# Both attentions of a two-layer block on eight cores: values and row sums by blocks of keys for all heads, and a release for each bank

## The chip, the cores and the metric

One Trainium2 chip, all eight cores. Each core computes one of the eight sequences (2048 tokens, width 1024) from end to end with its own copy of the weights; the cores do not exchange data. The metric is the device time of the slowest core in microseconds.

## The reference

Two layers, each with attention and a feed-forward part on a normalised input, added to the residual. Layer 0 has causal attention with 16 heads of width 64 and a dense feed-forward with ternary weights; layer 1 has full attention, whose heads are projected to rank 32, and a mixture of 8 experts, two per token.

```python
att = einsum('bhqd,bhkd->bhqk', q, k) * D_HEAD ** -0.5        # layer 0
att = att + (1 - tril(ones(T, T))) * -1e9
y = einsum('bhqk,bhkd->bhqd', softmax(att), v)

zq, zk, zv = q @ V, k @ V, v @ V                               # layer 1, rank 32
att = einsum('bhqr,bhkr->bhqk', zq, zk) / sqrt(32)
y = einsum('bhqk,bhkr->bhqr', softmax(att), zv) @ U.T
```

The change touches only how `softmax(att)` times the values is brought about.

## The kernel before

The stages follow one another: projections, `attention` (layer 0), output projection, feed-forward, layer 1's projections, `attention_and_routing`, the experts, the final combination. Within an attention, scores are made transposed: a block is 128 keys (partitions) by 512 queries (columns). An **entry** is such a block of one head. An **item** is a set of heads and 512 queries: two heads in layer 0 (8 sets x 4 query blocks = 32 items; query block `qi` sees `4*qi` full key blocks and four diagonal ones), four heads in layer 1 (16 items of 64 entries).

Entries are put into **groups** of up to three banks of PSUM, two of which alternate (banks 0 to 2 and 3 to 5, or 3 to 4). TensorE writes the scores of a group (line 452, line 1139), with each head in its own strip of the array's rows (64 or 32 rows). ScalarE takes the exponential of the whole group in one instruction and writes it as bf16 to a slot of `p` in SBUF (line 490, line 1224). Some groups later (`lag`: three in layer 0, two in layer 1) TensorE multiplies the slot with the values into one bank and with ones into a second (banks 6 and 7, or 5 and 6; line 470, line 1154), each head in its own strip of the array's columns; the second bank thus holds the row sums. In layer 0 a full group has three entries in the order of key block and head (heads 0, 1, 0, then 1, 0, 1), and a diagonal group is the four shrinking diagonal blocks of one head (512, 384, 256 and 128 columns), which VectorE masks first (lines 500 and 501). In layer 1 groups of three and two entries alternate.

When an item's last group is through, `finish` on VectorE copies the bank of the values, then the bank of the sums (lines 508 and 509, 1234 and 1235), takes the reciprocal and multiplies. The first values of the next item wait for both copies. The exponential of group n waits until the values of the group that used its slot are done (5 slots in layer 0, 4 in layer 1).

The order on each engine is written out: at step n TensorE issues the scores of group n, the values of group n - lag, and in layer 1 whatever `when` plans for that step: output projections, transposes, router logits and ranks of the 512 tokens whose heads are done. Those steps wait for VectorE's part of the one before. VectorE runs the same order: finish, then mask in layer 0; finish, then the planned steps in layer 1. In the layer-0 stage SyncE's DMAs fill the experts' input with zeros, in layer 1 their output; GpSimd prefetches the experts' first weights at the start of the layer-1 stage and later scatters the tokens.

Of the kernel before, what the change touches and what calls it, by code (L numbers as in the profile page):

```python
# [9 lines left out]
BF16 = mybir.dt.bfloat16  # L10
# [376 lines left out]
def attention(k, q, kk, v, y, P, causal, scale, zero, weights=(), prefetch=None):  # L387
# [4 lines left out]
    w = 128 // P  # L392
# [3 lines left out]
    if causal:  # L396
        for i, (g, qi) in enumerate(items):
            full = [(i, j, kc, 0) for kc in range(4 * qi) for j in range(P)]
            for a in range(0, len(full), 3):
                groups.append([(e, b * 512) for b, e in enumerate(full[a:a + 3])])  # L400
                width.append(512 * len(groups[-1]))
                diag.append(False)
            for j in range(P):
                groups.append([((i, j, 4 * qi + d, d), o) for d, o in ((0, 0), (1, 512), (3, 896), (2, 1024))])
                width.append(1280)
                diag.append(True)
    else:
        every = [(i, j, kc, 0) for i in range(len(items)) for kc in range(KC) for j in range(P)]
        for a in range(0, len(every), 3):
            groups.append([(e, b * 512) for b, e in enumerate(every[a:a + 3])])  # L410
            width.append(512 * len(groups[-1]))
            diag.append(False)
    ng = len(groups)
    lag = 3 if causal else 2
    nr = lag + 2
    segs = [sorted({e[0] for e, o in gr}) for gr in groups]
    nseg = [sum(len(s) for s in segs[:n]) for n in range(ng + 1)]
    ndiag = [sum(diag[:n]) for n in range(ng + 1)]
    last = {i: n for n in range(ng) for i in segs[n]}
    final = {e[:2]: e for gr in groups for e, o in gr}  # L420
    seen = set()
    with k.sbuf("at_p", [128, nr * 1536], BF16) as p, k.sbuf("at_raw", [128, 1024], F32) as raw, \
# [12 lines left out]
        @block.gpsimd  # L435
        def _(g):
            g.memset(zrow[:, :], 0.0).then_inc(zr, 1)
            for dst, src in weights:
                g.dma_start(out=dst.rearrange("p (c n) -> p c n", c=DC),
                            in_=src.rearrange("(c p) n -> p c n", p=128)).then_inc(k.cast_landed, 16)  # L440
                k.casts += 1
            if prefetch is not None:
                prefetch(g)

        @block.tensor
        def _(pe):
# [10 lines left out]
            def values(n):  # L457
                pe.wait_ge(ex, n + 1)
                if diag[n]:
                    pe.wait_ge(msk, ndiag[n + 1])  # L460
                for i in segs[n]:
                    part = [x for x in groups[n] if x[0][0] == i]
                    g, qi = items[i]
                    if i >= 1 and i not in {x[0] for x in seen}:
                        pe.wait_ge(cp, 2 * i)
                    for bank, ones in ((6, False), (7, True)):
                        started = set(seen)
                        for (i_, j, kc, d), o in part:
                            lhs = k.onesb[:, 0:w] if ones else v[:, kc * H * w + (g * P + j) * w:kc * H * w + (g * P + j) * w + w]
                            m = pe.matmul(k.bank(bank)[j * w:j * w + w, 128 * d:512], lhs,  # L470
                                          p[:, (n % nr) * 1536 + o:(n % nr) * 1536 + o + 512 - 128 * d],
                                          start=(i, j) not in started,
                                          stop=final[i, j] == (i, j, kc, d))
                            started.add((i, j))
                    seen.update(started)
                    m.then_inc(av, 1)

            for n in range(ng + lag):
                if n < ng:
                    scores(n)  # L480
                if n >= lag:
                    values(n - lag)

        @block.scalar
        def _(s):
            for n in range(ng):
                s.wait_ge(sc, n + 1)
                if n >= nr:
                    s.wait_ge(av, nseg[n - nr + 1])
# [4 lines left out]
        def _(vec):  # L494
# [79 lines left out]
def l0_attention(k, x_in, x_out, W, xg, w1, w2):  # L574
    with contextlib.ExitStack() as es:
# [4 lines left out]
        attention(k, q, kk, v, xln, 2, True, float(HD) ** -0.5, xg, weights=((wo, W["Wo"]),))  # L580
# [429 lines left out]
def attention_and_routing(k, zq, zk, zv, woz, bo, x_in, x_mid, router_w, ring, prefetch, ye, xg, pidx, cwt, ntile):  # L1010
# [15 lines left out]
    groups, width = [], []  # L1026
    for a in range(0, len(every), 5):
        for part in (every[a:a + 3], every[a + 3:a + 5]):
            if part:
                groups.append([(e, b * 512) for b, e in enumerate(part)])  # L1030
                width.append(512 * len(part))
    ng = len(groups)
    start = lambda n: n % 2 * 1536
    segs = [sorted({x[0][0] for x in gr}) for gr in groups]
    nseg = [sum(len(x) for x in segs[:n]) for n in range(ng + 1)]
    last = {i: n for n in range(ng) for i in segs[n]}
# [29 lines left out]
    with contextlib.ExitStack() as es:  # L1066
        sb = lambda name, shape, dt: es.enter_context(k.sbuf(name, shape, dt))
        p, y = sb("ar_p", [128, nr * 1536], BF16), sb("ar_y", [128, 2 * 4 * 512], BF16)
# [64 lines left out]
        def _(pe):  # L1133
            def scores(n):
                if n >= 2:
                    pe.wait_ge(ex, n - 1)
                for (i, j, kc), o in groups[n]:
# [786 lines left out]
```

## Time and profile before

| | us |
|---|---|
| runs | 4071.57, 4060.03, 4436.96 (median 4071.57) |
| profiled execution | 4056.07 |
| its span on the slowest core (core 5) | 4054.5 |
| layer-0 attention stage in that span | 217 to 594 |
| layer-1 attention and routing stage | 1464 to about 2130 |

Engine names in the rows: PE is TensorE's matmuls, PEld its weight loads, DVE is VectorE, ACT ScalarE, POOL GpSimd, SP SyncE. `L470` is line 470. Times are microseconds unless marked ns. A name as `at_p<-ps` is output and input; `ps` is PSUM. A bracket or a second column of idle time says how long the engine stood before the instructions and what ended that. Matmuls are pipelined and their ends are modelled, so the distance between starts tells more than a duration.

### The profile page before, as it was taken

How to read it: one execution, taken by the hardware profiler on the slowest of the kernel's cores; microseconds unless marked ns; L12 is line 12 of the kernel's file. 1: busy time of each engine (PE TensorE's matmuls, PEld its weight loads, DVE VectorE, ACT ScalarE, POOL GpSimd, SP SyncE). 2: the span in 40 equal slices, each digit the busy share in tenths (PEclk: the TensorE clock that was granted, in tenths of full speed). 3: DMA queues.
4: the chain of work that ended last, by engine and by line, in shares of the span. 5: the costliest groups of instructions: out<-in, count | busy, mean ns of one | idle time of the engine just before them, and what ended most of it. 6: DMA issues, size and time to landing. Idle time of an engine off the chain costs nothing. (4 is left out here: it accounts for less than half of the span.)

```text
span 4054.5 us, 50888 instructions; the slowest of 8 cores (3874.4 to 4054.5 us)
## 1 busy us (share of the span) xinstructions
PE 3336.1 (82%) x19220; PEld 1575.9 (39%) x19220; DVE 1097.7 (27%) x1683; ACT 1326.7 (33%) x1505; POOL 254.9 (6%) x295
## 2 busy tenths in 40 slices
PE   6988887789994688788875998669999999899940
PEld 3433333444442322222323444536645745344430
DVE  4445554931003512232331111102211201121004
ACT  2467652621220359678651111111110211111000
POOL 0000000000000000000001111100000101000013
PEclk9999988999996799788786999789999999899975
DMA  8992007731008259201116899994436869954497
GB/s 187 272 285 87 1 17 247 244 101 63 32 34 97 83 69 323 108 27 37 42 42 114 139 145 163 164 175 68 72 68 111 122 113 166 155 80 72 74 154 251
DMA packets 327093, 486.96 MB, mean 120 GB/s; under 512 B 27360, under 2 KB 232928, under 8 KB 326752
## 3 DMA queue, kind: packets, MB, share of 16 engines
q0 software_dynamic: 216624, 234.93, 38.7%
q1 hardware_dynamic: 110128, 247.54, 18.9%
q8 instruction: 208, 3.41, 0.3%
q14 instruction: 133, 1.09, 0.1%
HBM read 582.32 MB, written 118.23 MB: 173 GB/s over the span
## 5 line engine op out<-in xcount | busy, mean ns | idle before, releaser
L1548 PE MATMUL ps<-ex_xT,m_ring 128*128 128x384 bf16 (+3 forms) x6144 | 1025.0, 333 | 136.6 <-DMA m_ring<-L_ffn_w_up 68.6
L1548 PEld LDWEIGHTS ps<-ex_xT,m_ring 128*128 128x128 bf16 x6144 | 602.3, 102 | 559.9 <-issue 172.7
L1591 PE MATMUL ps<-m_ring,ex_h 128*128 128x512 bf16 x2240 | 501.7, 387 | 44.4 <-DMA m_ring<-L_ffn_w_down 37.6
L1224 ACT ACTIVATE ar_p<-ps 128x1536 bf16<-128x1536 f32 (+1 forms) x410 | 481.1, 1269 | 134.9 <-PE ps L1139 120.1
L1664 DVE TENSOR_TENSOR ex_h<-ps,ex_h 128x384 bf16<-128x384 f32 (+3 forms) x384 | 209.8, 547 | 984.2 <-ACT ex_h L1633 984.1
L1633 ACT ACTIVATE ex_h<-ps 128x384 bf16<-128x384 f32 (+3 forms) x384 | 184.9, 482 | 832.2 <-PE ps L1548 831.9
L1591 PEld LDWEIGHTS ps<-m_ring,ex_h 128*128 128x128 bf16 x2240 | 221.6, 100 | 321.4 <-issue 69.6
L490 ACT ACTIVATE at_p<-ps 128x1536 bf16<-128x1536 f32 (+3 forms) x200 | 263.7, 1331 | 109.5 <-PE ps L452 107.3
L1139 PE MATMUL ps<-b_zq,b_zk 32*128 32x512 bf16 x1024 | 186.8, 441 | 71.3 <-ACT ar_p L1224 64.1
L803 PE MATMUL ps<-f_xln,f_w1t 128*128 128x512 bf16 x1024 | 233.7, 386 | 5.1 <-ACT f_h L848 3.7
L817 PE MATMUL ps<-f_w2t,f_h 128*128 128x512 bf16 x1024 | 230.6, 384 | 0.0
L1154 PE MATMUL ps<-ar_p,b_zv 128*32 128x512 bf16 x1024 | 191.1, 450 | 21.7 <-DVE ar_raw L1235 21.2
L1678 DVE CAST ex_y<-ps 128x512 bf16<-128x512 f32 x70 | 48.4, 692 | 564.1 <-PE ps L1591 537.1
L1154 PE MATMUL ps<-ar_p,onesb 128*32 128x512 bf16 x1024 | 189.2, 445 | 0.0
L1633 ACT ACT_TABLE_LOAD x16 | 20.5, 1283 | 491.9 <-PE ps L1548 491.9
L470 PE MATMUL ps<-at_p,a_v 128*64 128x512 bf16 (+3 forms) x640 | 133.2, 375 | 42.0 <-DVE at_raw L509 41.2
L848 ACT ACTIVATE f_h<-ps,f_b 128x512 bf16<-128x512 f32 x128 | 87.8, 687 | 230.6 <-PE ps L803 230.3
L470 PE MATMUL ps<-at_p,onesb 128*64 128x512 bf16 (+3 forms) x640 | 155.8, 363 | 0.0
L1139 PEld LDWEIGHTS ps<-b_zq,b_zk 32*128 32x128 bf16 x1024 | 45.8, 93 | 269.1 <-issue 268.8
L803 PEld LDWEIGHTS ps<-f_xln,f_w1t 128*128 128x128 bf16 x1024 | 99.9, 99 | 122.8 <-issue 14.4
L817 PEld LDWEIGHTS ps<-f_w2t,f_h 128*128 128x128 bf16 x1024 | 99.0, 99 | 122.1 <-issue 10.7
L452 PE MATMUL ps<-a_q,a_k 64*128 64x512 bf16 (+3 forms) x640 | 129.5, 363 | 5.3 <-ACT at_p L490 2.7
(221 smaller groups left out, 2601.8 us busy)
## 6 DMA issues: line engine op xcount, KB each, us to landing
m_ring<-L_ffn_w_gate POOLq DMA_DIRECT2D x64, 1024.0 KB, 26.4
m_ring<-L_ffn_w_up POOLq DMA_DIRECT2D x64, 1024.0 KB, 33.7
m_ring<-L_ffn_w_down POOLq DMA_DIRECT2D x64, 1024.0 KB, 28.4
fp_in<-L_ffn_W SPq DMA_DIRECT2D x64, 512.0 KB, 6.0
xg<-at_zrow SPq DMA_DIRECT2D x16, 2048.0 KB, 22.5
f_in<-L_ffn_W SPq DMA_DIRECT2D x64, 512.0 KB, 4.8
ye<-ar_zrow SPq DMA_DIRECT2D x16, 2048.0 KB, 19.7
ex_xs<-xg SPq DMA_DIRECT2D x11, 1024.0 KB, 13.8
```

Source lines behind the costliest of these rows:

```text
L452: m = pe.matmul(k.psum[:, (n % 2) * 1536 + o:(n % 2) * 1536 + o + 512 - 128 * d], kk[j * w:j * w + w, g * T + kc * 128:g * T + kc * 128 + ...
L470: m = pe.matmul(k.bank(bank)[j * w:j * w + w, 128 * d:512], lhs, p[:, (n % nr) * 1536 + o:(n % nr) * 1536 + o + 512 - 128 * d], start=(i, ...
L490: s.activation(p[:, (n % nr) * 1536:(n % nr) * 1536 + width[n]], k.psum[:, (n % 2) * 1536:(n % 2) * 1536 + width[n]], AF.Exp, scale=scale) ...
L803: m = pe.matmul(k.bank(i % 2), w1t[:, dc * FF + fc * 128:dc * FF + fc * 128 + 128], xv[:, c % 2, dc, :], start=dc == 0, stop=dc == DC - 1)
L817: pe.matmul(k.bank(2 + n % 4), h[:, fc * 512 + t * 128:fc * 512 + t * 128 + 128], w2t[:, fc * D + hf * 512:fc * D + hf * 512 + 512], start ...
L1139: m = pe.matmul(k.psum[:, start(n) + o:start(n) + o + 512], zk[j * w:j * w + w, g * T + kc * 128:g * T + kc * 128 + 128], zq[j * w:j * w + ...
L1154: m = pe.matmul(k.bank(bank)[j * w:j * w + w, :], lhs, p[:, (n % nr) * 1536 + o:(n % nr) * 1536 + o + 512], start=kc == 0, stop=kc == KC - 1)
L1224: s.activation(p[:, (n % nr) * 1536:(n % nr) * 1536 + width[n]], k.psum[:, start(n):start(n) + width[n]], AF.Exp, scale=scale).then_inc(ex, 1)
L1548: m = pe.matmul(k.bank(2 * (i % 3) + half, w), weight_slot(ring, s)[:, dc * 512 + f % 4 * 128:dc * 512 + f % 4 * 128 + 128], xT[:, dc * CA ...
L1591: m = pe.matmul(k.bank(3 * dh + t % 3), h[:, fc * CAP + t * 128:fc * CAP + t * 128 + 128], weight_slot(ring, s0 + fc // 8)[:, (fc % 8) * 5 ...
L1633: s.activation(h[:, fc * CAP + o:fc * CAP + o + w], k.bank(2 * (i % 3), w), AF.Silu).then_inc(sil[e], 1)
L1664: v.tensor_mul(ht, k.bank(2 * (i % 3) + 1, w), ht).then_inc(hdn[e], 1)
```

## The change

Layer 0 (`attention`): the general arguments go (it is called in one way only), the lag becomes two groups and the slots six. Groups of the exponentials are as before; beside them there are **batches** for the values: two successive full groups of an item, or its two diagonal groups. A batch's entries are sorted by key block and head, so that the two heads alternate, and its matmuls are issued two steps after its last group. Layer 1: `p` becomes a ring of 20 slots of one entry; values and sums are issued for a whole key block (four entries, all four heads) at the step, two behind, in whose group the block's last entry lies. In both, the first values of an item wait for the first copy of the previous item alone, and the first sums for the second. VectorE's order in layer 0 is now mask, then finish.

```diff
-    groups, width, diag = [], [], []
...
-    lag = 3 if causal else 2
-    nr = lag + 2
+    P, w, lag, nr, scale = 2, 64, 2, 6, float(HD) ** -0.5
...
+        batches += [range(n, min(n + 2, n1)) for n in range(n0, n1, 2)] + [range(n1, n1 + 2)]
+    batch_of = {n: b for b, ns in enumerate(batches) for n in ns}
+    due = {ns[-1] + lag: b for b, ns in enumerate(batches)}
...
-            def values(n):
-                pe.wait_ge(ex, n + 1)
...
-                    if i >= 1 and i not in {x[0] for x in seen}:
-                        pe.wait_ge(cp, 2 * i)
+            def values(b):
+                pe.wait_ge(ex, batches[b][-1] + 1)
+                if diag[batches[b][-1]]:
+                    pe.wait_ge(msk, ndiag[batches[b][-1] + 1])
+                part = [(e, n % nr * 1536 + o) for n in batches[b] for e, o in groups[n]]
+                part.sort(key=lambda a: (a[0][2], a[0][1]))
+                i = part[0][0][0]
+                g, qi = items[i]
+                for bank, ones in ((6, False), (7, True)):
+                    if i >= 1 and part[0][0][2] == 0:
+                        pe.wait_ge(cp, 2 * i - (not ones))
+                    for (i_, j, kc, d), o in part:
...
+                m.then_inc(av, 1)
             for n in range(ng + lag):
                 if n < ng:
                     scores(n)
-                if n >= lag:
-                    values(n - lag)
+                if n in due:
+                    values(due[n])
...
                 if n >= nr:
-                    s.wait_ge(av, nseg[n - nr + 1])
+                    s.wait_ge(av, batch_of[n - nr] + 1)
...
             for n in range(ng + lag):
-                if n >= lag:
-                    for a, i in enumerate(segs[n - lag]):
-                        if last[i] == n - lag:
-                            finish(i, nseg[n - lag] + a + 1)
                 if n < ng and diag[n]:
                     mask(n)
+                if n in due and diag[batches[due[n]][-1]]:
+                    finish(groups[batches[due[n]][-1]][0][0][0], due[n] + 1)
...
-    P, w, lag, nr, scale = 4, 32, 2, 4, float(R) ** -0.5
+    P, w, lag, slots, scale = 4, 32, 2, 20, float(R) ** -0.5
...
-            def values(n):
-                pe.wait_ge(ex, n + 1)
...
+            def values(b):
+                i, kc = divmod(b, KC)
+                g, qi = items[i]
+                pe.wait_ge(ex, group_of[4 * b + 3] + 1)
+                for bank, ones in ((5, False), (6, True)):
+                    if i >= 1 and kc == 0:
+                        pe.wait_ge(cp, 2 * i - (not ones))
+                    for j in range(P):
...
                 if lag <= n < end:
-                    values(n - lag)
+                    for a in groups[n - lag]:
+                        if a % P == P - 1:
+                            values(a // P)
...
-                    if n >= nr:
-                        s.wait_ge(av, nseg[n - nr + 1])
+                    if groups[n][-1] >= slots:
+                        s.wait_ge(av, (groups[n][-1] - slots) // P + 1)
```

## Rows read from the trace of the kernel before

**Rows 1.** Busy time by stretch, layer-0 attention; the first line names the columns
```profile
core 5: us, PE busy (x) PEld busy (x) DVE busy (x) ACT busy (x) POOL busy (x), PEclk, DMA share, GB/s
217.00:594.40 377.40, 332.33 (x1920) 130.50 (x1920) 196.23 (x253) 264.94 (x201) 1.70 (x2) 0.94 0.31 95
```

**Rows 2.** Groups by line and form, layer-0 attention: count, busy us, mean ns, idle before
```profile
L490 ACT ACTIVATE at_p<-ps 128x1536 bf16<-128x1536 f32 x120 | 172.5, 1450 | 45.6 <-PE ps L452 43.7
...
L490 ACT ACTIVATE at_p<-ps 128x1280 bf16<-128x1280 f32 x64 | 79.1, 1237 | 54.5 <-PE ps L452 54.3
...
L500 DVE TENSOR_TENSOR at_p<-at_p,stair 128x384 bf16<-128x384 bf16 x64 | 22.9, 358 | 96.2 <-ACT at_p L490 96.0
```

**Rows 3.** Waits, layer-0 attention: us in total, times, longest
```profile
PE ps L470 <- DVE at_raw L509: 41.2, 31, 2.2
```

**Rows 4.** Timeline of PE in layer 0: start us, us, instructions, count, idle before
```profile
395.66 0.60 PE L452 MATMUL ps<-a_q,a_k 64*128 64x512 bf16 x3
396.19 0.62 PE L470 MATMUL ps<-at_p,a_v 128*64 128x512 bf16 x3
...
397.18 0.71 PE L452 MATMUL ps<-a_q,a_k 64*128 64x512 bf16 x4
...
402.06 0.71 PE L452 MATMUL ps<-a_q,a_k 64*128 64x512 bf16 x4
...
403.91 0.60 PE L452 MATMUL ps<-a_q,a_k 64*128 64x512 bf16 x3
```

**Rows 5.** Timeline of DVE: first copies of four finishes (items 1, 3, 0, 1)
```profile
423.31 0.69 DVE L508 COPY at_raw<-ps 128x512 f32<-128x512 f32 x1 [5.30 <-PE ps L470]
...
453.74 0.69 DVE L508 COPY at_raw<-ps 128x512 f32<-128x512 f32 x1 [1.13 <-PE ps L470]
...
459.39 0.69 DVE L508 COPY at_raw<-ps 128x512 f32<-128x512 f32 x1
...
471.13 0.69 DVE L508 COPY at_raw<-ps 128x512 f32<-128x512 f32 x1 [5.26 <-PE ps L470]
```

**Rows 6.** Busy time by stretch in the layer-1 stage, columns as in rows 1
```profile
1466.00:1600.00 134.00, 109.68 (x801) 25.74 (x804) 21.34 (x16) 124.35 (x109) 6.43 (x8) 0.90 1.04 240
1600.00:1630.00 30.00, 26.15 (x193) 6.83 (x190) 11.92 (x20) 26.01 (x23) 0.00 (x0) 0.96 1.04 360
1630.00:1650.00 20.00, 13.45 (x68) 3.02 (x65) 12.59 (x15) 9.96 (x9) 0.00 (x0) 0.59 0.50 197
1650.00:1690.00 40.00, 38.20 (x240) 17.06 (x238) 6.89 (x13) 24.53 (x21) 0.00 (x0) 0.71 0.12 41
1690.00:1735.00 45.00, 33.12 (x222) 7.07 (x221) 13.34 (x35) 33.15 (x29) 8.00 (x8) 0.73 0.12 47
1735.00:2060.00 325.00, 272.30 (x1799) 80.54 (x1796) 94.82 (x168) 243.29 (x209) 15.70 (x16) 0.80 0.11 40
2060.00:2092.00 32.00, 26.68 (x193) 6.08 (x191) 5.33 (x4) 28.78 (x26) 0.00 (x0) 0.88 0.00 1
```

**Rows 7.** Timeline of PE in layer 1 after an item's start, clock 1.00
```profile
1564.24 0.38 PE L1154 MATMUL ps<-ar_p,b_zv 128*32 128x512 bf16 x1 [1.61 <-DVE ar_raw L1235]
...
1564.76 0.39 PE L1139 MATMUL ps<-b_zq,b_zk 32*128 32x512 bf16 x2
...
1565.62 0.39 PE L1139 MATMUL ps<-b_zq,b_zk 32*128 32x512 bf16 x3
...
1566.49 0.39 PE L1139 MATMUL ps<-b_zq,b_zk 32*128 32x512 bf16 x2
```

**Rows 8.** Timeline of ACT in layer 1: a chain of exponentials without a pause
```profile
1480.59 20.45 ACT L1224 ACTIVATE ar_p<-ps 128x1536 bf16<-128x1536 f32 x18 [0.49 <-PE ps L1139]
```

**Rows 9.** Timeline of PE in layer 1 at the lower clock, one pair of groups
```profile
1629.73 0.61 PE L1139 MATMUL ps<-b_zq,b_zk 32*128 32x512 bf16 x3 [3.45 <-ACT ar_p L1224]
...
1632.76 0.61 PE L1139 MATMUL ps<-b_zq,b_zk 32*128 32x512 bf16 x3
```

**Rows 10.** Busy time of ten us at the start of the layer-1 stage, and of ten later
```profile
1470.00:1480.00 10.00, 10.00 (x52) 1.52 (x48) 0.00 (x0) 8.31 (x7) 2.43 (x3) 0.50 1.04 135
...
1570.00:1580.00 10.00, 8.26 (x69) 2.16 (x69) 0.00 (x0) 10.00 (x10) 0.00 (x0) 1.00 1.05 345
```

More of the change, by code:

```diff
@@ L384, in _, with attention @@
                     vec.reduce_sum(k.absum[:, i:i + 1], staged(a), axis=AX.X, apply_absolute_value=True).then_inc(sumv, 1)
-def attention(k, q, kk, v, y, P, causal, scale, zero, weights=(), prefetch=None):
+def attention(k, q, kk, v, y, zero, weights=()):
     nc = k.nc
-    w = 128 // P
+    P, w, lag, nr, scale = 2, 64, 2, 6, float(HD) ** -0.5
     sc, ex, msk, av, cp, rc, zr = k.sems("at_scores", "at_exp", "at_mask", "at_av", "at_copied", "at_recip", "at_zero")
     items = [(g, qi) for g in range(H // P) for qi in range(4)]
-    groups, width, diag = [], [], []
[L396 to L410, printed above, removed]
@@ L411, in attention @@
+    groups, width, diag, batches = [], [], [], []
+    for i, (g, qi) in enumerate(items):
+        full = [(i, j, kc, 0) for kc in range(4 * qi) for j in range(P)]
+        n0 = len(groups)
+        for a in range(0, len(full), 3):
+            groups.append([(e, b * 512) for b, e in enumerate(full[a:a + 3])])
             width.append(512 * len(groups[-1]))
             diag.append(False)
+        n1 = len(groups)
+        for j in range(P):
+            groups.append([((i, j, 4 * qi + d, d), o) for d, o in ((0, 0), (1, 512), (3, 896), (2, 1024))])
+            width.append(1280)
+            diag.append(True)
+        batches += [range(n, min(n + 2, n1)) for n in range(n0, n1, 2)] + [range(n1, n1 + 2)]
@@ L455, in scores @@
                 m.then_inc(sc, 1)
-            def values(n):
-                pe.wait_ge(ex, n + 1)
[L459 to L463, printed above, removed]
-                    if i >= 1 and i not in {x[0] for x in seen}:
-                        pe.wait_ge(cp, 2 * i)
[L466 to L476, printed above, removed]
+            def values(b):
[10 more added lines that the diff above has]
+                    for (i_, j, kc, d), o in part:
+                        lhs = k.onesb[:, 0:w] if ones else v[:, kc * D + (g * P + j) * w:kc * D + (g * P + j) * w + w]
+                        m = pe.matmul(k.bank(bank)[j * w:j * w + w, 128 * d:512], lhs, p[:, o:o + 512 - 128 * d],
+                                      start=kc == 0, stop=kc == 4 * qi + 3)
+                m.then_inc(av, 1)
             for n in range(ng + lag):
@@ L1022, in attention_and_routing @@
     ld, st = (ld0, ld1, ld2, ld3), (st0, st1, st2, st3)
-    P, w, lag, nr, scale = 4, 32, 2, 4, float(R) ** -0.5
+    P, w, lag, slots, scale = 4, 32, 2, 20, float(R) ** -0.5
     items = [(g, qi) for qi in range(4) for g in range(4)]
     every = [(i, j, kc) for i in range(16) for kc in range(KC) for j in range(P)]
[L1026 to L1032, printed above, removed]
+    first = [a + b for a in range(0, len(every), 5) for b in (0, 3) if a + b < len(every)]
+    ng = len(first)
+    groups = [range(a, b) for a, b in zip(first, first[1:] + [len(every)])]
+    group_of = {a: n for n in range(ng) for a in groups[n]}
     start = lambda n: n % 2 * 1536
-    segs = [sorted({x[0][0] for x in gr}) for gr in groups]
-    nseg = [sum(len(x) for x in segs[:n]) for n in range(ng + 1)]
-    last = {i: n for n in range(ng) for i in segs[n]}
+    slot = lambda a, n=1: p[:, a % slots * 512:a % slots * 512 + n * 512]
+    last = [group_of[64 * i + 63] for i in range(16)]
     end = ng + lag
@@ L1136, in scores @@
                     pe.wait_ge(ex, n - 1)
[L1137 removed]
+                for b, a in enumerate(groups[n]):
+                    i, j, kc = every[a]
                     g, qi = items[i]
[L1139 removed]
+                    m = pe.matmul(k.psum[:, start(n) + b * 512:start(n) + b * 512 + 512],
                                   zk[j * w:j * w + w, g * T + kc * 128:g * T + kc * 128 + 128],
@@ L1341, in _ @@
             for n in range(end + 1):
-                if lag <= n < end:
-                    for a, i in enumerate(segs[n - lag]):
-                        if last[i] == n - lag:
-                            finish(i, nseg[n - lag] + a + 1)
+                if n - lag in last:
+                    finish(last.index(n - lag))
                 for kind, *arg in when.get(n, ()):
```

37 lines of the change are left out of this document (11 added, 26 removed).

## The prediction, made before the result was known

> **What bounds the kernel now.** First the busy time by stretch. Both attention stages are bound neither by DMA nor by one engine alone: in the layer-0 stage ScalarE (ACT) is busy 265 of 377 us and TensorE (PE) 332 [rows 1]; in the layer-1 stage ACT is 93% busy over the first four items, which carry no routing work, and 74% from 1735 to 2060 us [rows 6]. The floor of both stages is the exponentials on ACT, and the question in each stretch is what keeps ACT waiting.
>
> Layer 0 first. An undisturbed full step on PE (scores of one group, values and sums of another) runs from 395.66 to 397.18: 1.52 us, just above the 1.45 us of the exponential that it feeds [rows 2, 4]. A 512-column pass at the upper clock level takes 512/2.4 GHz = 0.213 us, so the step is six passes (1.28) and 0.24 of changing between scores and values. Six, because three entries of two heads (0, 1, 0) take two passes in each of scores, values and sums: two heads use different halves of the array and run side by side, the third entry has to follow the first. A diagonal step, where a group is four blocks of one head, runs from 402.06 to 403.91: 1.85 us against 1.24 us of ACT [rows 2, 4]; its 1280 columns go through three times one after the other (3 x 0.533 + 0.25). At each new item PE also waits for both copies of the previous item's banks, 41 us over 31 items [rows 3]. The DVE rows show the period of one head pair: finishes at 423.31, 453.74, 459.39, 471.13 [rows 5]: item 1 to item 3 takes 30.43, item 3 to item 0 takes 5.65 (finishes back to back, VectorE sets it), item 0 to item 1 takes 11.74; the sum is 47.8.
>
> Layer 1. With the clock at its upper level ACT needs 20.45 us for 18 groups, 1.136 a group or 2.27 a pair (five entries) [rows 8], while a free-running PE step takes 0.87 (1565.62 to 1566.49), 1.74 a pair [rows 7]: ACT is the bound there already. At the lower level (1.2 GHz) PE needs 3.03 a pair (1629.73 to 1632.76) [rows 9] and is the bound. The difference per step, 0.645, is three passes of 0.213: again three passes and about 0.22 of switching. So the loss in this stage is the stretches at the lower clock, the wait at each new item (1.61 us on DVE's second copy [rows 7]) and the routing steps.
>
> **The change, part by part.**
>
> *Values by key blocks, layer 1.* Scores stay: 8 groups (20 entries, four pairs) are 8 passes. Values and sums now come as five blocks of all four heads, 5 x 2 passes if four column strips run side by side as three do now (a step with three entries is no longer than one with two [rows 7]), with five switches of 0.22. Full clock: 18 x 0.213 + 1.1 = 4.95, or 1.24 a pair; lower level: 18 x 0.427 + 1.1 = 8.8, or 2.2 a pair, for the first time under ACT's 2.27. Four strips are not in the trace; the bounds are one pass (as three) and two passes, which give 1.24 and 1.77 a pair; I take one pass, since the nearest row shows no cost for the third strip.
>
> *What that is worth, by the ACT idle of each stretch* [rows 6]. 1466 to 1600: idle 9.7, all of it lower clock and new items; I keep 1.5, gain 8. 1600 to 1630 (projections): idle 4.0; a projection is five passes (1.07), so a pair with one falls from 2.8 (1.74 + 1.07) to 2.3, ACT's pace; gain 3. 1630 to 1650: idle 10.0; PE sits behind VectorE's normalisation, which the change leaves; gain 2 for the shorter item wait. 1650 to 1690 (transposes and logits between the groups, mean clock 0.71): idle 15.5. PE is the bound; ten pairs save 10 x 0.48 at the upper and 10 x 0.83 at the lower level, so 5 to 8, and up to 13 if the clock then stays up; I take 8. 1690 to 1735: idle 11.9, much of it waits outside PE's work; gain 3. The chunk gains 16 of 41 us idle. The two later chunks (1735 to 2060, idle 82) in the same proportion: 32. The tail (idle 3.2): 2. Together 58, and back-to-back exponentials save a little more; I take 60, bounds 30 and 80.
>
> *Values by key blocks, layer 0.* Two full groups now make one batch: scores 4 passes, values and sums 6 passes instead of 8, one switch instead of two: 10 x 0.213 + 0.24 = 2.37 for two groups, 1.19 each, under ACT. Chained, ACT's group is shorter than the row's single one: 1.136 for 1280 columns on average [rows 8] against 1.237 alone, so 1.35 for 1536. The order is now a light step (scores only) and a heavy one, with 0.3 us of slack for PE in two groups (2.70 - 2.37). Bounds are ACT's own 1.35 and the present 1.52 a group; I take 1.39, near ACT's own because of that slack. A diagonal pair has two heads of equal widths side by side: 4 x 0.533 + 0.25 = 2.4 for two groups, 1.2 each, instead of 1.85.
>
> *Each bank released by its own copy; order on VectorE.* The next item's values wait for the first copy alone (0.69 us less [rows 5]), and the sums' wait for the second lies behind the values' passes. Since a batch of full groups is due two steps after its last group, the copies of interior items are done before they are asked for: that wait goes to nothing, hidden by two steps of 1.39; without this cover it is some 0.7 us an item. What is late next is the finish chain around the short item 0. On DVE mask now stands ahead of finish: the finish of item 3 waits for the mask of item 0's second group, about 1 us later than its values; behind it are queued only the next finish and masks.
>
> *One head pair after.* Item 3 to item 0: 5.65, finishes back to back as now. Item 0 to item 1: item 0's finish (5.65), then the two masks of item 1 (0.36 for the first instruction [rows 2], with the second some 0.6 each as an estimate), then its diagonal values (1.3) and latency: 8.3. Item 1 to 2: five groups of 1536, a small one, two diagonal: 5 x 1.39 + 0.55 + 2.4 = 9.9. Item 2 to 3: 8 x 1.39 + 2.4 + 1 (mask first) = 14.5. Sum 38.4. The gap at the short items will still let the clock fall there; PE's part of that chain then costs up to 2.5 more. I take 40. The stage's present mean is 377.4/8 = 47.2 [rows 1], so the gain is 8 x 7.2 = 58; bounds 45 (41.5 a pair) and 70.
>
> *p's slots.* Layer 0 six slots with a lag of two, layer 1 twenty slots of one entry: the exponential of group n waits for values that PE issued at least three steps earlier; cost nothing, hidden by those steps (one step, 1.1 to 1.4 us, if that were wrong). No DMA is added, moved or queued behind another; GpSimd and SyncE are not touched.
>
> *The clock, a rule against the change.* What the rows show: with the loop at ACT's pace, PE waiting for ACT in each pair, the granted clock stays 1.00 (1570 to 1580) [rows 10]; the lower level at 1629.73 stands behind an idle of 3.45 us [rows 9]. The changed loop does the same matmuls at the same pace in fewer passes, so PE's short waits grow from 0.55 to 1.0 us a pair, and its long gaps shrink. By the nearest row the sum stands. The Trainium skill, "TensorE: Matmul & The Clock Gate", section "A second HAM failure mode: psum-queue depth-cycling", says that PE idling briefly between groups of matmuls while it cycles through PSUM banks makes the clock swing between its levels; by that rule the added idle would turn the sum into the second rival below, some 4150. No row here shows short waits alone doing so.
>
> **Sum.** 58 + 60 = 118 us off the profiled execution's 4056: 3938. The median of the runs shown is 4072 and the lowest 4060, so a timed run is some 10 above it: 3947.
>
> **Rivals.**
> Half a gain: layer 1 gets nearly nothing, layer 0 its 45 to 58. Either four column strips do not run as one pass (with two, PE stays at 1.77 a pair and only the waits at new items go, 15 x about 1), or layer 1 stays at the lower clock: pairs then take ACT's 2.27, but projections, transposes and logits take twice as long and eat it up. About 60 in all, 4007. For it: layer 1's routing stretches have a mean clock of 0.59 to 0.73 now [rows 6]. Against: the three-strip step [rows 7], the clock at ACT's pace [rows 10]. Chance 0.20.
> The clock falls in both stages because PE waits more often. At the lower level throughout, a head pair of layer 0 would need 80 passes of 0.427 (34.2), nine switches and four diagonal pairs of 4.5, with the boundary some 59 us: 8 x 11.8 = 94 lost; layer 1 would be 205 x 2.2 = 451 for PE and some 170 for steps and waits, as now. Against my sum this crosses zero where about six tenths of the stages are at the lower level, and ends at some 4150: slower by 2%. For it: the added waits. Against: in layer 0 PE has only 0.3 us of slack in 2.7, and [rows 10]. Chance 0.05.
> The change doesn't reach the end because later stages take the gain back: the experts' weights are asked for at the start of the layer-1 stage and the DMA share falls to 0.11 long before its end [rows 6], so nothing there waits for time that attention gives up. About 4060; chance 0.05.
>
> **How the numbers follow.** My case has 0.70: 3905 to 3985. The range for 8 in 10 takes in the half gain: 3900 to 4030. Faster by over 2% (below 3990; about what a measurement can tell) 0.73: nearly all of my case and a little of the half gain. Within 2%: 0.22. Slower by over 2%: 0.05, the clock.
>
> **What would show it.** In the changed trace: layer-0 finishes with a period near 40 us instead of 47.8; diagonal values of two heads in 0.53 us for eight matmuls; ACT idle in layer 0 about 60 us instead of 112; values of four heads in one pass (0.21 to 0.23 from values to sums); exponentials at 1.136 a group in long chains; PE's wait on the second copy gone. Wrong would be: a granted clock below 0.8 in 1466 to 1600, values and sums of one block over 0.7 us at the upper level, or ACT waiting for slots.

## The result and the profile after

The change makes the kernel about 1% faster: the medians of all runs are 4046.81 us and, before, 4074.02. Some executions have one half of the chip's cores at a lower clock; without them the runs are 4021 to 4028 against 4060 to 4076, a ratio of 0.990 with a 95% interval of 0.986 to 0.994, and the times below leave them out too. The prediction had 3947, with 3900 to 4030 as its range, and a gain of 3%. The profiled execution took 4027.76, its slowest core 4026.2.

The stages, from the start of the first exponential to the start of the last, as a mean over the eight cores of the profiled execution:

| | before | after | forecast change | measured change |
|---|---|---|---|---|
| layer-0 attention | 369.8 us | 319.7 | -58 | -50 |
| layer-1 attention | 604.6 us | 611.2 | -60 | +7 |

So layer 0 did nearly what was forecast and layer 1 gave nothing. Together they are 43 us less; the spans of the eight cores fell by 30 in the mean (4001.6 to 3971.7) in this execution and by 46 (to 3955.8) in that of the same kernel run once more (`after_again`, below), where the two stages together are 3 us shorter; so what lies outside the attentions varies by some 13 us from one execution to the next, and the stage lengths are the surer measure. The busy time by stretch on core 7, to hold against [rows 1, 6] (the layer-1 stage begins some 40 us earlier now):

```profile
core 7: us, PE busy (x) PEld busy (x) DVE busy (x) ACT busy (x) POOL busy (x), PEclk, DMA share, GB/s
221.00:546.00 325.00, 265.99 (x1912) 106.83 (x1912) 196.13 (x253) 253.46 (x201) 0.00 (x0) 0.89 0.36 111
...
1440.00:1560.00 120.00, 108.84 (x703) 19.53 (x705) 16.00 (x12) 112.55 (x95) 0.00 (x0) 0.50 1.07 254
...
1640.00:1685.00 45.00, 36.22 (x235) 9.85 (x231) 10.93 (x35) 32.90 (x29) 8.00 (x8) 0.51 0.16 59
1685.00:2028.00 343.00, 283.23 (x1848) 80.14 (x1848) 100.15 (x172) 255.61 (x218) 15.70 (x16) 0.58 0.10 38
```

In layer 0 ACT's idle time fell from 112 to 72 us. In layer 1 the column to read is PEclk: 0.50 over the first four items, where [rows 6] have 0.90, and 0.51 and 0.58 further on, where they have 0.73 and 0.80 (the stretches from 1690 and from 1735). PE is no less busy than before (91% of the first items, where it was 82%) though it goes through fewer passes.

Layer 0's period, from VectorE's timeline: first copies of items 3, 0, 1, 2 and 3, to hold against [rows 5].

```profile
300.91 0.69 DVE L494 COPY at_raw<-ps 128x512 f32<-128x512 f32 x1
...
306.55 0.69 DVE L494 COPY at_raw<-ps 128x512 f32<-128x512 f32 x1
...
316.51 0.69 DVE L494 COPY at_raw<-ps 128x512 f32<-128x512 f32 x1 [2.91 <-PE ps L460]
...
327.10 0.69 DVE L494 COPY at_raw<-ps 128x512 f32<-128x512 f32 x1 [1.60 <-PE ps L460]
...
341.97 0.68 DVE L494 COPY at_raw<-ps 128x512 f32<-128x512 f32 x1
```

The intervals are 5.64, 9.96, 10.59 and 14.87, a period of 41.06 instead of 47.8. TensorE's wait before the values of item 1, and the busy time from item 0's copy to item 1's:

```profile
307.38 0.64 PE L460 MATMUL ps<-at_p,a_v 128*64 128x512 bf16 x2 [3.45 <-DVE at_raw L494]
```

```profile
306.55:316.51 9.96, 9.13 (x46) 3.34 (x48) 6.23 (x9) 4.03 (x3) 0.00 (x0) 0.52 1.05 345
```

Layer 1: TensorE's timeline over eight groups with its three waits for exponentials, up to the next like the first; then ScalarE's.

```profile
1441.65 0.61 PE L1120 MATMUL ps<-b_zq,b_zk 32*128 32x512 bf16 x3 [0.36 <-ACT ar_p L1206]
1442.19 0.62 PE L1135 MATMUL ps<-ar_p,b_zv 128*32 128x512 bf16 x4
1442.59 0.65 PE L1135 MATMUL ps<-ar_p,onesb 128*32 128x512 bf16 x4
1443.17 0.60 PE L1120 MATMUL ps<-b_zq,b_zk 32*128 32x512 bf16 x2
1444.01 0.61 PE L1120 MATMUL ps<-b_zq,b_zk 32*128 32x512 bf16 x3 [0.24 <-ACT ar_p L1206]
...
1446.44 0.61 PE L1120 MATMUL ps<-b_zq,b_zk 32*128 32x512 bf16 x3 [0.30 <-ACT ar_p L1206]
...
1451.84 0.61 PE L1120 MATMUL ps<-b_zq,b_zk 32*128 32x512 bf16 x3 [0.36 <-ACT ar_p L1206]
```

```profile
1440.05 9.70 ACT L1206 ACTIVATE ar_p<-ps 128x1536 bf16<-128x1536 f32 x8 [0.50 <-PE ps L1120]
1450.24 9.70 ACT L1206 ACTIVATE ar_p<-ps 128x1536 bf16<-128x1536 f32 x8 [0.50 <-PE ps L1120]
```

Four values follow one another in 0.40 us (1442.19 to 1442.59), one pass at the lower level. Twenty entries, eight groups, take 10.19 us: 2.55 a pair, where the chain of [rows 8] needs 2.27. Every eight groups ScalarE waits 0.50 us for scores, and the 9.70 between the waits are 0.61 more than eight groups of [rows 8] (9.09). At the lower level (1.2 GHz) the changed loop is still slower than ScalarE's own chain.

### The profile page after: what moved, and what is told of

Read it like the earlier page. It is cut to its first block and busy times, and to the rows that moved or that the text cites. A ratio compares the mean times of both kernels' runs of the same rounds, so it can differ in the third digit from the quotient of the medians.

```text
span 4026.2 us, 50799 instructions; the slowest of 8 cores (3852.0 to 4026.2 us)
## 1 busy us (share of the span) xinstructions
PE 3330.6 (83%) x19284; PEld 1552.8 (39%) x19284; DVE 1103.6 (27%) x1685; ACT 1327.9 (33%) x1505; POOL 255.6 (6%) x295
## 5 line engine op out<-in xcount | busy, mean ns | idle before, releaser
L1528 PE MATMUL ps<-ex_xT,m_ring 128*128 128x384 bf16 (+2 forms) x6144 | 1038.4, 334 | 103.1 <-issue 58.9
L1571 PE MATMUL ps<-m_ring,ex_h 128*128 128x512 bf16 x2304 | 517.2, 388 | 40.1 <-DMA m_ring<-L_ffn_w_down 32.8
L1206 ACT ACTIVATE ar_p<-ps 128x1536 bf16<-128x1536 f32 (+1 forms) x410 | 490.2, 1235 | 131.3 <-PE ps L1120 106.0
L1120 PE MATMUL ps<-b_zq,b_zk 32*128 32x512 bf16 x1024 | 228.8, 564 | 75.7 <-ACT ar_p L1206 73.0
L476 ACT ACTIVATE at_p<-ps 128x1536 bf16<-128x1536 f32 (+3 forms) x200 | 253.4, 1332 | 68.9 <-PE ps L442 67.1
L1135 PE MATMUL ps<-ar_p,onesb 128*32 128x512 bf16 x1024 | 154.3, 593 | 0.0
L787 PEld LDWEIGHTS ps<-f_xln,f_w1t 128*128 128x128 bf16 x1024 | 101.5, 101 | 130.8 <-issue 36.2
L1135 PE MATMUL ps<-ar_p,b_zv 128*32 128x512 bf16 x1024 | 149.6, 575 | 1.8 <-DVE ar_raw L1216 1.5
L442 PE MATMUL ps<-a_q,a_k 64*128 64x512 bf16 (+3 forms) x640 | 120.3, 372 | 30.0 <-ACT at_p L476 27.3
L1415 POOL DMA_DIRECT2D m_ring<-L_ffn_w_gate x64 | 56.7, 886 | 1114.7 <-PEq L1577 561.5
L290 PE MATMUL ps<-a_xln,fp_w 128*128 128x512 bf16 x512 | 114.6, 386 | 8.4 <-ACT a_xln L316 4.3
## 6 DMA issues: line engine op xcount, KB each, us to landing
m_ring<-L_ffn_w_up POOLq DMA_DIRECT2D x64, 1024.0 KB, 32.8
```

Source lines behind the costliest of these rows:

```text
L290: m = pe.matmul(k.bank(n % 4), w[:, dc * D + ic * 128:dc * D + ic * 128 + 128], xln[:, dc * T + ti * 512:dc * T + ti * 512 + 512], start=d ...
L442: m = pe.matmul(k.psum[:, (n % 2) * 1536 + o:(n % 2) * 1536 + o + 512 - 128 * d], kk[j * w:j * w + w, g * T + kc * 128:g * T + kc * 128 + ...
L476: s.activation(p[:, (n % nr) * 1536:(n % nr) * 1536 + width[n]], k.psum[:, (n % 2) * 1536:(n % 2) * 1536 + width[n]], AF.Exp, scale=scale) ...
L787: m = pe.matmul(k.bank(i % 2), w1t[:, dc * FF + fc * 128:dc * FF + fc * 128 + 128], xv[:, c % 2, dc, :], start=dc == 0, stop=dc == DC - 1)
L1120: m = pe.matmul(k.psum[:, start(n) + b * 512:start(n) + b * 512 + 512], zk[j * w:j * w + w, g * T + kc * 128:g * T + kc * 128 + 128], zq[j ...
L1135: m = pe.matmul(k.bank(bank)[j * w:j * w + w, :], lhs, slot(4 * b + j), start=kc == 0, stop=kc == KC - 1)
```

## The experiments

All stage lengths are means over the eight cores of a profiled execution; "the first items" are the intervals between the first copies of consecutive items at the start of layer 1 (before: 30.1 to 32.7 us over the eight cores; after: 32.8 and 32.9 on every core). An item's 64 entries are 25.6 groups; at the 1.136 us of [rows 8] that is 29.1, their floor.

### Each attention alone

`l0_only` has the changed `attention` with `attention_and_routing` as before; `l1_only` the reverse.

> The changed layer-0 attention with layer 1's attention as before. If the two parts add up, layer 0 alone carries the gain: the period of a head pair falls from 47.8 to about 40 us, the stage loses about 50 us, layer 1's items take 31 us as before, and the whole is about 4025 (ratio 0.988). If layer 0's gain is taken back later (the feed-forward or the experts waiting longer), the ratio is above 0.995 although the period is 40.

> Layer 0 as before with the changed layer-1 attention. Clock theory: the granted clock stays at 0.50 through the four items without routing work, which take 33 us instead of 31, and the ratio is 1.000 to 1.008. If the low clock in layer 1 came from something that the changed layer 0 brings (an earlier start of the stage, another phase), the clock would rise to 1.00 after some 15 us as before, the items would take 29 to 30 us and the ratio would be about 0.985.

Layer 0 alone: 4015.47 us (before, beside it, 4052 and 4076); layer 0 takes 321.0, layer 1 601.6, the first items 30.1 to 32.7. Layer 1 alone: 4068.51, which is no change; layer 1 takes 607.5, the first items 32.3 to 33.4. The whole gain is layer 0's. The second run also answers a rival: its layer-1 stage starts 1445 to 1489 us into the span, about where that of before does, and the clock over the first items is low all the same (0.50 to 0.55), so the earlier start that the changed layer 0 brings is not the reason. The same hundred microseconds of layer 1, first with the order of before (`l0_only`), then changed (`after_again`, the change itself a second time):

```profile
1440.00:1540.00 100.00, 79.29 (x639) 20.48 (x636) 16.00 (x12) 96.40 (x86) 0.00 (x0) 1.00 1.08 280
```

```profile
1440.00:1540.00 100.00, 90.69 (x587) 16.30 (x585) 16.01 (x12) 93.84 (x79) 0.00 (x0) 0.50 1.03 274
```

The DMA share is nearly the same; the clock is at its upper level in the one and at its lower in the other, and ScalarE starts 79 instructions instead of 86.

### More work for TensorE: the scores twice

```diff
-                for b, a in enumerate(groups[n]):
+                for b, a in list(enumerate(groups[n])) * 2:
```

> The changed kernel, but layer 1's scores are computed twice into the same place (16 passes for 20 entries instead of 8; the result is the same). Clock theory (TensorE has too few passes for the clock to rise): the clock rises to 1.00 in the first four items although work was added; at the upper level 26 passes of 0.213 and the switches are 6.6 us for 20 entries, under ScalarE's 9.1, so items take 29 to 30 us; the routing stretches may lose some of it; ratio about 0.975. Strip theory (it is the four column strips at once, or the order, that holds the clock down or costs the time): the clock stays at 0.50, 26 passes of 0.427 and the switches are 12.2 us for 20 entries, items take 39 us, ratio 1.01 or more.

The kernel got slower, 4101.05 us, with 681.6 in layer 1. Three stretches of its layer 1 on core 5 show that the clock did rise, and fell back:

```profile
1484.00:1496.00 12.00, 9.27 (x101) 2.05 (x98) 4.16 (x3) 12.00 (x11) 0.00 (x0) 0.97 1.07 351
1496.00:1502.00 6.00, 6.00 (x44) 0.98 (x38) 0.00 (x0) 4.16 (x4) 0.00 (x0) 0.50 0.98 310
1502.00:1520.00 18.00, 14.17 (x154) 3.36 (x152) 4.30 (x3) 17.88 (x17) 0.00 (x0) 0.99 1.06 306
```

Item intervals on this core were 30.0, 32.8 and 36.2. It is one of three cores whose first item took 30.0; on the other five it took 34.8 to 39.1, and the clock over the first three items was 0.56 to 0.87. At 0.97 ScalarE is busy all 12 us, at 0.50 only 4.16 of 6: scores stand on ScalarE's path, so doubling them costs most just where the clock is low. Half a confirmation at most: the clock rose with more work, on some cores and for a while, but this work was in the wrong place.

### More passes from the same matmuls: another order

```diff
-                for bank, ones in ((5, False), (6, True)):
+                for bank, ones, js in ((5, False, (0, 1)), (6, True, (0, 1)), (5, False, (2, 3)), (6, True, (2, 3))):
...
-                    for j in range(P):
+                    for j in js:
```

> The changed kernel, but a key block's matmuls in layer 1 go in the order values of heads 0, 1, sums of 0, 1, values of 2, 3, sums of 2, 3: the same matmuls in three passes instead of two, no work added. Clock theory: 23 passes for 20 entries are close to the 24 of before, so the clock rises some 15 us into the stage as it did before, items then take 29 to 30 us, ratio about 0.98. If the number of passes is not what matters, the clock stays at 0.50, PE needs 10.9 us for 20 entries, items take 35 us, ratio 0.995 to 1.0.

It took 4018.6 us with 606.0 in layer 1 (first items 32.6 to 33.3), like the change itself, and neither of the two forecasts: the edit does not make three passes. TensorE's timeline:

```profile
1458.97 0.39 PE L1120 MATMUL ps<-b_zq,b_zk 32*128 32x512 bf16 x3 [0.98 <-ACT ar_p L1206]
1459.29 0.41 PE L1135 MATMUL ps<-ar_p,b_zv 128*32 128x512 bf16 x4
1459.52 0.40 PE L1135 MATMUL ps<-ar_p,onesb 128*32 128x512 bf16 x4
1459.88 0.39 PE L1120 MATMUL ps<-b_zq,b_zk 32*128 32x512 bf16 x2
1461.23 0.39 PE L1120 MATMUL ps<-b_zq,b_zk 32*128 32x512 bf16 x3 [0.95 <-ACT ar_p L1206]
1461.55 0.41 PE L1135 MATMUL ps<-ar_p,b_zv 128*32 128x512 bf16 x4
```

Values and sums of a block take 0.59 us, as two passes and a switch do. The same rows are a short stretch of the changed loop at the upper clock, and there it does what the prediction said: 2.26 us a pair (1459.29 to 1461.55), ScalarE's pace, with TensorE waiting 0.95 in it. And then the clock falls (the stretch busy time of the same core):

```profile
1457.50:1463.50 6.00, 3.11 (x37) 0.80 (x29) 0.00 (x0) 6.00 (x6) 0.00 (x0) 1.00 1.12 139
1463.50:1469.50 6.00, 5.64 (x39) 1.12 (x39) 1.05 (x2) 5.50 (x6) 0.00 (x0) 0.53 1.17 123
1469.50:1497.00 27.50, 25.00 (x160) 4.56 (x162) 4.28 (x3) 25.42 (x22) 0.00 (x0) 0.50 1.10 154
```

No gap like the 3.45 us of [rows 9] stands before this fall: TensorE's longest wait in the stretch at the upper clock is 0.98.

### The order of before, each bank released by its own copy

Layer 0 changed; in layer 1 the wait moves inside the loop over the banks, nothing else.

```diff
-                    if i >= 1 and part[0][0][1:] == (0, 0):
-                        pe.wait_ge(cp, 2 * i)
                     for bank, ones in ((5, False), (6, True)):
+                        if i >= 1 and part[0][0][1:] == (0, 0):
+                            pe.wait_ge(cp, 2 * i - (not ones))
```

> The changed layer-0 attention; layer 1 in the order of before, with one part of the change: the next item's first values wait for the first copy alone, the sums for the second. If each copy's own release is worth the 0.69 us of a copy, items without routing work fall from 30.1 us (changed layer 0 alone) to 29.4, the 15 starts give 5 to 10 us, and the whole is about 4015. If the step behind the wait is hidden by ScalarE's queue anyway, the items stay at 30.1 and the time at that of the changed layer 0 alone (4020).

4015.15 us, ratio 0.985 (0.972 to 0.997); layer 1 takes 596.5, 5 less than in `l0_only`. Two executions of one kernel differ by 4 (607.2 and 611.2 for the change), so the stage alone does not show this gain; the first items do. The first two take 29.9 on all eight cores, against 30.1 to 32.7, and the clock holds: its mean is 1.00 in all 16 of these intervals, as in `split_finish_release` below, which has the same layer 1, but in only 8 of 16 in `l0_only`. What differs there is TensorE's wait at an item's start: 0.94 and 0.65 us here, 1.54 and 1.25 in `l0_only`. The release is the useful part of layer 1's edit, and small.

### Extra passes only at the start

The scores twice in the first 20 groups of layer 1 alone (`* (2 if n < 20 else 1)`), to learn whether a clock once up stays up.

> The changed kernel with layer 1's scores computed twice in the first 20 groups only (some 25 us). Clock theory: the clock rises while the extra passes last and falls back to 0.50 within some 10 us after they end, with no gap of more than 1 us before the fall; the later items take 33 us. If the low clock is only a matter of how the stage starts (once up, it stays), it stays at 1.00 to the end of the fourth item and items 2 to 4 take 29 to 30 us.

The clock did not rise even while the extra passes ran (0.50 from 1430 us on); 4028.28 us, first items 32.8 to 33.3. This tells nothing of whether it would have stayed.

### Less work in the order of before

Layer 0 changed, layer 1 in its old order, but the row sums of only the first of the 16 key blocks (the other sums are left out: `if ones and kc > 0: continue`). At most three strips run side by side, as before, and the work is less.

> The changed layer 0; layer 1 in the order of before, by groups, but the sums are computed for the first of an item's 16 key blocks only (the other sums are left out, so the row sums are too small). For 20 entries TensorE has 8 passes of scores, 8 of values, about 1 of sums and 8 changes of 0.22: 5.4 us of ScalarE's 9.1, as little as in the changed loop, but without four strips at once and without key blocks. Clock theory: the clock stays at or falls to 0.50 in the four items without routing work, as in the changed kernel, and these take 30 us or more with the clock low. Strip theory: the clock is 1.00 as in the order of before, since nothing but TensorE's load is changed.

```profile
1440.00:1540.00 100.00, 91.31 (x404) 17.75 (x402) 15.99 (x12) 92.87 (x79) 0.00 (x0) 0.50 1.03 254
```

Beside the row of `l0_only`: 404 matmuls instead of 639, and the clock is 0.50 instead of 1.00. The first two items take 32.1 to 32.3 instead of 30.1 to 32.7 (on average 32.3 instead of 30.8), layer 1 618.4 instead of 601.6; a single execution, of 4018.19 us. Neither four strips nor the order by key blocks is needed for the lower clock; less work on TensorE is enough, and the stage is slower for it.

### More work where it is off ScalarE's path: values and sums twice

The changed kernel, each values and sums matmul of layer 1 added twice; the factor of two cancels in the division.

```diff
-                    for j in range(P):
+                    for r, j in [(r, j) for r in range(2) for j in range(P)]:
...
+                        m = pe.matmul(k.bank(bank)[j * w:j * w + w, :], lhs, slot(4 * b + j), start=kc + r == 0,
+                                      stop=kc + r == KC)
```

> The changed kernel, but layer 1's values and sums are each added twice (the factor of two cancels in the division): 8 + 20 passes and the switches are 7.1 us for 20 entries at the upper level, about as busy as the loop of before (7.0), with four strips at once. Clock theory: the clock rises and holds near 1.00 in the four items without routing work, as in the loop of before, and they take 29 to 31 us; the routing stretches lose. Strip theory: the clock stays at 0.50 and these items take 42 us (13.1 for 20 entries).

> The changed kernel with layer 1's values and sums each added twice and nothing else: the clock near 1.00 in the items without routing work. Clock theory: not slower than the changed kernel although TensorE does 1.6 times the passes, about 4010 to 4025 against 4025. Strip theory: 4060 or more.

> The changed kernel, unaltered, beside the others on one chip: about 4025, ratio 0.99; the measure for the three others.

`fill_values` and `values_twice` are the same kernel. A single execution of the first took 4024.9 us (layer 1: 594.6); on four of the eight cores its clock rose late, and the first item took 33.2 to 39.5, on the others 29.9. Timed beside the unaltered change: 4002.23 against 4012.84 us, ratios to before of 0.984 (0.976 to 0.992) and 0.986 (0.978 to 0.994), which overlap. The stage tells them apart better: 592.8 us against 607.2. Three executions with this layer 1 (`fill_values`, `values_twice` and `split_finish_twice` below) have 592.8 to 595.7, three with the unaltered one (the change twice and `l1_only`) 607.2 to 611.2. First the opening of layer 1, then its routing part from 1640 us to the end of the stage, where the same number of ScalarE's instructions is left in both; the two rows of `values_twice`, then the routing part of the unaltered change, all on core 5:

```profile
1440.00:1540.00 100.00, 82.44 (x1066) 26.56 (x1058) 21.11 (x16) 96.49 (x85) 0.00 (x0) 1.00 1.06 263
...
1640.00:1992.00 352.00, 295.46 (x3386) 106.52 (x3378) 107.94 (x193) 292.70 (x256) 23.70 (x24) 0.94 0.12 43
```

```profile
1640.00:2011.00 371.00, 324.65 (x2150) 86.52 (x2142) 107.75 (x192) 301.32 (x256) 23.71 (x24) 0.58 0.11 41
```

With about 1.6 times the passes (20 entries: 8 for scores and 20 for values and sums, instead of 8 and 10) TensorE is busy for less time, the clock is 1.00 and 0.94 instead of 0.50 and 0.58, and the stage is 14 us shorter. But 14 is not 60: in the routing part ScalarE is still idle for 59 of 352 us (70 of 371 at the lower clock). And the order of before with its banks released one by one is as fast in layer 1 without any extra pass (596.5 in `l1_release`, 594.8 in `split_finish_release`): the order by key blocks has shown no gain of its own there.

### The finish of layer 0 parted

What the prediction called late next in layer 0 was the finish chain around the short item. Here `finish` becomes two: the copies at once, into one of three buffers (`take`), and the reciprocal and product later (`scale_item`), behind the next items' masks and copies. Layer 1 is that of `l1_release` in the first kernel and that of `values_twice` in the second.

```diff
-            def finish(i, done):
+            def take(i, done):
...
+            def scale_item(i):
```

> Layer 0 changed as here, but finish is parted: the two copies are made when the item's values are done, into one of three buffers, and reciprocal and product come later, where no mask or copy waits behind them. Layer 1 in the order of before with each copy's own release. If VectorE's serial finishes around the short items set the 15.4 us from item 3 to item 1, the period of a head pair falls from 40.9 to about 36 us, layer 0 loses another 40 us, and the whole is about 3980 (ratio 0.977). If that stretch is set by TensorE at the lower clock instead, the period stays at 40 and the time at 4015.

> The same layer 0; layer 1 as changed, with values and sums each added twice, which keeps TensorE as busy as the loop of before. Clock theory: as fast as the run with layer 1 in the order of before, about 3980, since ScalarE sets the pace in both. If the extra passes cost time in the routing stretches, 10 to 20 us more.

VectorE's timeline in the first of them, the copies of items 1, 3, 0 and 1:

```profile
305.28 0.69 DVE L494 COPY at_raw<-ps 128x512 f32<-128x512 f32 x1 [1.60 <-PE ps L460]
305.88 0.68 DVE L495 COPY at_raw<-ps 128x512 f32<-128x512 f32 x1
306.48 3.34 DVE L503 RECIPROCAL at_inv<-at_raw 128x512 f32<-128x512 f32 x1
...
333.58 0.69 DVE L494 COPY at_raw<-ps 128x512 f32<-128x512 f32 x1
...
335.91 0.69 DVE L494 COPY at_raw<-ps 128x512 f32<-128x512 f32 x1 [1.05 <-PE ps L460]
...
342.47 0.69 DVE L494 COPY at_raw<-ps 128x512 f32<-128x512 f32 x1 [1.60 <-PE ps L460]
```

The busy time from item 0's copy to item 1's, on the same core:

```profile
335.91:342.47 6.56, 5.96 (x51) 2.62 (x49) 2.28 (x7) 5.59 (x5) 0.00 (x0) 1.00 0.00 0
```

Items 3 and 0 (333.58 and 335.91) are now 2.33 us apart instead of 5.64, item 1 comes 6.56 behind instead of 9.96, and from item 1 to item 1 the period is 37.2 (36 was expected). The clock from item 0 to item 1 is 1.00 instead of 0.52, so the gain there is made of both, the shorter chain on VectorE and the higher clock; they were not separated. Layer 0 falls from 320 to 291.4 and 291.8 us (40 less was expected). The kernels take 3984.5 us (ratio 0.980, 0.974 to 0.986) and 3973.6 (0.976, 0.970 to 0.983): the fastest two of the study. Beside each other the runs are 3976 to 3995 and 3961 to 3981 against 4011 to 4026 for the change, so both are faster than it and than before; the two are not told apart.

## Why the prediction was wrong

**Layer 0: right.** Period 41.06 for 40, gain 50 for 58. The intervals were forecast as 5.65, 8.3 (and up to 2.5 more at a lower clock), 9.9 and 14.5, and are 5.64, 9.96, 10.59 and 14.87. The mean clock of the stage fell as well (0.94 to 0.89), and item 0 to 1 is the interval that the text had given to that. TensorE still waits for a copy, 29.7 us in 20 waits (41.2 in 31 before [rows 3]). The waits of the interior items are nearly gone, as forecast (0.2 us or none), but seven of the 20 are of 3.45 us, the one before item 1's values, which is longer than before (2.23). The place was named rightly: with the finish parted the stage lost another 29 us. ScalarE's idle time, 72 us where about 60 was given as a sign, fits that.

**Layer 1: the passes were right.** Four strips run as one pass (0.23 us at the upper clock in `three_passes`, 0.40 at the lower), and the wait for the second copy is gone: TensorE waits 1.5 us in the whole stage, for the first copy, where it waited 21.2 for the second. At the upper clock the loop runs at 2.26 us a pair with a wait of about 1.0, as worked out.

**Layer 1: the step that failed is the paragraph on the clock.** "By the nearest row the sum stands" took the granted clock of a ScalarE-paced loop [rows 10] over to a loop that does the same in fewer passes. That row holds for its own load alone. The changed loop has the clock at 0.50 in the first items and at 0.59 over the stage (0.84 before), and `old_order_few_sums` shows that taking work from TensorE brings it there in the old order too; `fill_values` and `values_twice` show that giving work back brings it up. So the saved passes were paid for with nearly twice the time of each pass (0.40 us for 0.23). How much of the missing 67 us (60 less forecast, 7 more measured) the clock accounts for is shown only in part: raising it gave 14 us back, with extra passes in the way. The text had named the sign of this itself (a granted clock below 0.8 in 1466 to 1600), and had a case for it in the rival of half a gain, at 0.20; the price there, 4007, was within 21 us of the profiled execution. That rival let the pairs keep ScalarE's 2.27, which they did not. The rival of a falling clock, at 0.05, gave a reason nearer to what the runs show (TensorE waits more often) and a fair price for layer 1 (451 + 170 = 621, measured 611), and was wrong in layer 0.

The trace of before had a sign against that paragraph which none of its rows shows. On core 5 the clock falls in the first items at 1501.4 and 1532.1 too, and TensorE's waits there, at the start of an item, are not 3.45 us but 1.54 and 1.25 (columns as in [rows 1]):

```profile
1481.00:1501.40 20.40, 15.85 (x128) 4.08 (x126) 1.34 (x3) 20.04 (x18) 0.00 (x0) 1.00 1.18 138
1501.40:1504.80 3.40, 3.40 (x17) 0.56 (x17) 3.30 (x1) 1.64 (x2) 0.00 (x0) 0.50 1.27 160
1504.80:1532.10 27.30, 21.85 (x180) 5.60 (x176) 1.82 (x3) 27.27 (x25) 0.00 (x0) 1.00 1.05 165
1532.10:1538.90 6.80, 6.49 (x34) 1.10 (x34) 4.21 (x3) 4.94 (x5) 0.00 (x0) 0.50 1.02 313
```

```profile
1501.38 0.59 PE L1154 MATMUL ps<-ar_p,b_zv 128*32 128x512 bf16 x1 [1.54 <-DVE ar_raw L1235]
...
1532.41 0.61 PE L1154 MATMUL ps<-ar_p,b_zv 128*32 128x512 bf16 x2 [1.25 <-DVE ar_raw L1235]
```

The loop of before thus lost its upper clock at some of these waits and kept it at others (1.61 us at 1564.24 [rows 7]). The clock of 1.00 in [rows 10] was not one with room to spare.

The Trainium skill, "TensorE: Matmul & The Clock Gate", section "A second HAM failure mode: psum-queue depth-cycling", says that short idle times between groups of matmuls make the clock swing between its levels. The prediction weighed it and did not follow it, since none of its rows showed it. The runs agree with it in that no long wait is needed: the stretch at the upper clock in `three_passes` ends with no wait over 0.98 us in it. They differ in that the clock of the changed loop does not swing in the first items but stays at 0.50.

**A term mis-sized.** "2.2 a pair, for the first time under ACT's 2.27" should have made the lower clock harmless in the first items. Measured are 2.55: TensorE is busy for 108.84 of 120 us, 9.24 of the 10.19 of 20 entries, where the sum had 8.8; and the order is uneven (blocks of four entries against groups of three and two), so that ScalarE waits 0.50 in eight groups though TensorE itself waits 0.90 in three waits. The other 0.61 us on ScalarE are pauses too short for a row of their own, or exponentials that overlap less; the trace does not part them.

**Whether the sum of 60 holds at the upper clock is not shown.** It gave some 40% of ScalarE's idle time in the routing part to TensorE's passes. The nearest run is `values_twice`, with the clock at 0.94 there but with extra passes: 59 of 352 us are still idle, and its whole stage is 12 us shorter than before, not 60. TensorE's waits for VectorE in these 352 us add up to 17, so most of the idle time has TensorE at work on something else (transposes, logits, the doubled passes); how much of it is the extra passes was not measured apart.

Left open: what the changed order would give at the upper clock without extra passes, which no kernel here reached for long; why the clock fell back in `fill_scores`; and why it did not rise at all in `fill_start`.

## What to carry to other kernels

Before thinning TensorE's work in a loop that another engine paces, read the granted clock of that loop and work out the loop at the lower level: if it is slower there than the pacing engine, the saving can gain nothing or cost time, and repeated work off that engine's path can be worth more than no work, once the clock is up. A row of the granted clock holds for the load it was read at, not for a lighter one. Where a short item follows a long one, look for a chain of copy, reciprocal and product on VectorE that holds a bank: take the copies first and the arithmetic later.

## What the runs showed of the hardware

- Fewer matmuls, lower clock, longer stage: 404 against 639 in 100 us, 0.50 against 1.00, 618.4 against 601.6 us (`old_order_few_sums`, `l0_only`). And 1066 matmuls in the same time at 1.00 keep TensorE busy for less time (82.44 us, `values_twice`) than 587 at 0.50 (90.69, `after_again`).
- In the order of before the clock fell at some waits of 1.54 and 1.25 us. With these waits at 0.94 and 0.65 (`l1_release`) its mean stayed at 1.00 in the first two items of all eight cores.
- Matmuls in different strips of columns do not hold one another up by the order in which they are issued: eight of them, in the order values 0 and 1, sums 0 and 1, values 2 and 3, sums 2 and 3, took 0.59 us, the time of two passes and a switch (`three_passes`).
- Four strips of 32 columns take 0.23 us for 512 columns at the upper clock, as three strips do; one strip takes 0.21 (`three_passes`; before, at 1565.94 and 1564.24 us).
